# The last token tile's shared network moved behind the experts, as two experts of half its inner width

### What does this kernel compute?

```python
x = x + tanh(g_xattn[0]) * xattn(layernorm(x), itok, ctx, ctx, ctx)
# ffn, on h = layernorm(x):
scores = softmax(h @ gate_weight.T)              # 64 experts, 3 of 8 groups, top 6
buf = zeros((E * C, H)).at[slot].set(h[tok])     # C = 192 rows per expert, the last one shared by the overflow
out = einsum(silu(buf @ Wg[e].T) * (buf @ Wu[e].T), Wd[e])   # M = 352
y = sum over six of out[slot] * topk_w
shared = silu(h @ Sg.T) * (h @ Su.T) @ Sd.T      # MS = 704 = 2 * 352
x = x + tanh(g_ffn[0]) * (y + shared)
```

### What was edited?

The shared network leaves out the last token tile: the fourth group has three tiles (`tiles_in`), so 384 columns. That tile passes instead through two further experts (numbers 64 and 65), whose weights are the halves of the shared network and stand in the same arrays; they have 128 rows, loaded straight from `x1_rows`, and their down products add up in one bank, which is added to `fb`'s last tile. The tile's x1 is copied to `out` in DRAM. The first expert's rows are turned after two of the last group's down tiles, and the routing's steps and list products stand earlier. Gate and up of an expert are ordered anew: the 128 tile and the 96 tile together (`expert_pair`), then the other 128 tile (`expert_single`); ScalarE and VectorE work on the pair with one instruction. The weight splits are two chunks in place of four. Of the overflow products 12 stand ahead of the last expert's last part. Cut to its core:

```diff
+DEFER = 2
-MT = [P, P, M - 2 * P]
+MT = [P, M - 2 * P, P]
+NSH = NTOK - 1
-        GU_CHUNKS = [(k * 2 * M, 2 * M, P) for k in range(KH)]
+        GU_CHUNKS = [(c * 4 * M, 4 * M, P) for c in range(2)]
+        def tiles_in(g):
+            return GROUP if g + 1 < NGRP else GROUP - 1
+        HOT_STEPS = (0, 2, 4, 6, 7, 8, 9, 10, 12, 14, NTOK)
+        def sums(i, lo):
+            return PS[:, 2:4, lo:lo + CAP] if i == 0 else PS[:, 6:8, lo:lo + CAP]
...
 sync
+            sp.dma_start(out_tiled[:, NTOK - 1, :], x1_tiled[:, NTOK - 1, 0:H]).then_inc(s_st[GROUP - 1], 16)
...
+                sp.dma_start(xg[:, par, 0, 0:H], x1_tiled[:, NTOK - 1, H:2 * H]).then_inc(s_xv[par], 16)
+            load_gu(E, 0)
             store_last(E - 4, 0)
             load_d(E - 1, 1)
+            load_deferred_rows(E, 0)
+            load_gu(E + 1, 1)
+            store_last(E - 3, 1)
+            load_d(E, 0)
+            load_deferred_rows(E + 1, 1)
+            store_last(E - 2, 0)
+            load_d(E + 1, 1)
...
 scalar, an expert's step (VectorE's answers to it)
-                    keep_x_lo(e - 1, q, 2)
-                    hi_act(e - 1, q, 1)
-                    hi_gu(e + 1, q, 0)
-                    silu(e - 1, 2)
-                    hi_gu(e + 1, q, 1)
-                    hi_act(e - 1, q, 2)
-                keep_x_lo(e, par, 0)
-                    hi_gu(e + 1, q, 2)
-                silu(e, 0)
-                    hi_gu(e + 1, q, 3)
-                hi_act(e, par, 0)
-                    hi_x(e + 1, q)
-                hi_d(e, par, 0)
-                    rows_out(e - 1, q)
-                hi_d(e, par, 1)
-                keep_x_lo(e, par, 1)
-                hi_d(e, par, 2)
-                silu(e, 1)
+                    keep_x_lo(e - 1, 2)
+                    hi_d(e - 1, q, 2)
+                    silu(e - 1, 1)
+                        hi_gu(e + 1, q, 0)
+                keep_x_lo(e, 0)
+                    hi_act(e - 1, q, 1)
+                    hi_gu(e + 1, q, 1)
+                keep_x_lo(e, 1)
+                    hi_x(e + 1, q)
+                silu(e, 0)
+                hi_d(e, par, 0)
+                hi_d(e, par, 1)
+                    rows_out(e - 1, q)
+                hi_act(e, par, 0)
...
 tensor, the last group of the shared network
-            lists(4)
-            lists(5)
+            lists(8, 9, 10)
             gate_up(3, 1)
-            lists(6)
+            lists(11, 12)
             gate_up(3, 2)
-            lists(7)
+            lists(13, 14)
             gate_up(3, 3)
-            lists(8)
+            lists(15)
             gate_up(3, 4)
-            lists(9)
             gate_up(3, 5)
-            turn_x(0, 0)
-            downs(3, nothing)
+            downs(3, lambda q: turn_x(0, 0) if q == 0 else None)
...
 tensor, an expert
-            def expert_gate_up(e, par, m):
...
-                for u in range(2):
-                    for k in range(KH):
-                        mm(PS[0:r, b0 + u, 0:2 * CAP], w_part(par, 0, lo, r),
-                           xT[:, par, k, :, :].rearrange("p t n -> p (t n)"), start=(k == 0), stop=False)
-                        last = mm(PS[0:r, b0 + u, 0:CAP], w_part(par, 1, lo, r), xT[:, par, k, 0, :],
-                                  start=False, stop=(k == KH - 1))
+            def expert_pair(e, par):
+                pe.wait_ge(s_xlo, e + 1)
+                if later(e):
+                    pe.wait_ge(s_cg, 3 * e - 2)
+                for u in range(2):
+                    if u == 1:
+                        if later(e):
+                            pe.wait_ge(s_cg, 3 * e)
+                        else:
+                            pe.wait_ge(s_res, NSH - 1)
+                    for k in range(KH):
+                        if u == 0 and k % 2 == 0:
+                            pe.wait_ge(s_wglo, 2 * e + k // 2 + 1)
+                        wh, wl = expert_weights(e, par, u, k, 0)
+                        of_hi(e, par, 2 + 4 * u, k, MT[0], wh, first=(k == 0))
+                        of_lo(e, par, 2 + 4 * u, k, MT[0], wl, last=(k == KH - 1))
+                        wh, wl = expert_weights(e, par, u, k, 1)
+                        if k == 0:
+                            of_hi(e, par, 3 + 4 * u, k, MT[1], wh, first=True)
+                            of_lo(e, par, 3 + 4 * u, k, MT[1], wl)
+                        else:
+                            of_lo(e, par, 3 + 4 * u, k, MT[1], wl)
+                            last = of_hi(e, par, 3 + 4 * u, k, MT[1], wh, last=(k == KH - 1))
+                    last.then_inc(s_cgu, 1)
+            def expert_single(e, par):
+                pe.wait_ge(s_cg, 3 * e + 2)
...
             def stepC(e, par, back=True, more=True):
-                expert_gate_up(e, par, 0)
+                expert_pair(e, par)
                 if more:
                     turn_x(e + 1, 1 - par)
                 if back:
                     expert_down(e - 1, 1 - par)
-                expert_gate_up(e, par, 1)
-                expert_gate_up(e, par, 2)
+                expert_single(e, par)
...
 tensor, the end
-            stepC(E - 1, 1, more=False)
-            expert_down(E - 1, 1)
-            keep_warm(7, 22)
+            stepC(E - 1, 1)
+            stepC(E, 0)
+            expert_pair(E + 1, 1)
+            deferred_down(E, 0)
             pe.wait_ge(s_opp, 1)
             pe.wait_ge(s_llo, 1)
-            for i in range(NTOK):
+            pe.wait_ge(s_cg, 3 * (E + 1) + 1)
+            over_tiles(range(12))
+            expert_single(E + 1, 1)
+            over_tiles(range(12, NTOK))
+            deferred_down(E + 1, 1)
...
 gpsimd, the last adds
+                if r == 7:
+                    pool.wait_ge(s_vo, 1)
```

More of the change, by code:

```diff
@@ L46 @@
 E, M = 64, 352
-MT = [P, P, M - 2 * P]
+DEFER = 2
+MT = [P, M - 2 * P, P]
+MO = [0, 2 * P, P]
+MD = [0, 2, 1]
 CAP = 192
@@ L251, in build @@
         last_p = c_("last_p", [2 * E, 2, H], F32R)
-        fb = sb("fb", [P, NTOK, H], F32, at=xs_at)[0]
-        d_ = region(raw_at)
+        fb = sb("fb", [P, NTOK, H], F32, at=parts_at)[0]
+        d_ = region(xrow_at)
         over_p = d_("over_p", [2 * E, NTOK, P], F32R)
-        assert 8 * NTOK * P <= 4 * WE
+        assert NTOK * P <= GROUP * H and NTOK * H <= 2 * WE
         PS = ctx.enter_context(nc.psum_tensor("PS", [P, 8, H], F32))
@@ L415, in load_gu @@
             def load_gu(e, par):
-                wait_apart(sp, s_wglo, 0 if isinstance(e, int) and e < 2 else KH * (e - 1))
+                wait_apart(sp, s_wglo, 0 if isinstance(e, int) and e < 2 else 2 * (e - 1))
                 o = par * WE
@@ L695, in _ @@
                         keep_h(m + 2)
+                    if g == 2 and 2 <= m < 5:
+                        hot_ids(2 * m - 3)
+                    if g == 3 and m < 3:
+                        hot_ids(11 + 2 * m)
                     hi_actB(g, m)
@@ L701, in _ @@
                         over_copy(m - 2)
[L702 to L705, removed]
+                    if g == 2 and 1 <= m < 5:
+                        hot_ids(2 * m - 2)
+                    if g == 3 and m < 2:
+                        hot_ids(12 + 2 * m)
                 if g + 1 < NGRP:
@@ L774, in stepC @@
                 if back:
[L775 to L791 removed]
+                    keep_x_lo(e - 1, 2)
+                    hi_d(e - 1, q, 2)
+                    silu(e - 1, 1)
+                    if more:
+                        hi_gu(e + 1, q, 0)
+                keep_x_lo(e, 0)
+                if back:
+                    hi_act(e - 1, q, 1)
+                if more:
+                    hi_gu(e + 1, q, 1)
+                keep_x_lo(e, 1)
                 if more:
                     hi_x(e + 1, q)
+                silu(e, 0)
                 hi_d(e, par, 0)
+                hi_d(e, par, 1)
                 if back:
                     rows_out(e - 1, q)
[L797 to L800 removed]
+                hi_act(e, par, 0)
             act.wait_ge(s_gu, 6 * NGRP)
[L803 to L804 removed]
+            hi_gu(0, 0, 0)
+            hi_gu(0, 0, 1)
+            hi_gu(1, 1, 0)
             hi_x(0, 0)
[L806 to L807 removed]
             stepC(0, 0, back=False)
@@ L814, in _ @@
             stepC(E - 2, 0)
-            stepC(E - 1, 1, more=False)
[L816 to L822, removed]
+            stepC(E - 1, 1)
+            stepC(E, 0)
+            keep_x_lo(E, 2)
+            hi_d(E, 0, 2)
+            silu(E, 1)
+            keep_x_lo(E + 1, 0)
+            hi_act(E, 0, 1)
+            for q in range(GROUP):
+                act.wait_ge(s_st[q], 16 * NGRP)
             act.wait_ge(s_twice, 16)
@@ L825, in _, with keep_over @@
                                  ACT.Copy).then_inc(s_ophi, 1)
-            rows_out(E - 1, 1)
+            keep_x_lo(E + 1, 1)
+            silu(E + 1, 0)
+            hi_d(E + 1, 1, 0)
+            hi_d(E + 1, 1, 1)
+            hi_act(E + 1, 1, 0)
             act.wait_ge(s_ll, 64)
```

(216 more changed lines are left out.)

144 lines of the change are left out of this document (68 added, 76 removed).

### Where does the old version spend its time?

One profiled execution on the slowest core, in us unless ns is written; L12 is line 12 of the kernel. 1 busy time (PEld: TensorE's weight loads), 2 busy tenths in 40 slices (PEclk: granted clock), 3 DMA queues, 4 the chain that ended last, 5 costly groups with the idle time before them and its releaser, 6 DMA issues.

```text
span 1142.2 us, 22615 instructions
## 1 busy us (share of the span) xinstructions
PE 1077.8 (94%) x6420; PEld 955.2 (84%) x6421; DVE 928.0 (81%) x1991; ACT 729.1 (64%) x1403; POOL 472.0 (41%) x362
## 2 busy tenths in 40 slices
PE   3999989999999699999999999999999999999981
PEld 3788866688788589999999999999999999999981
DVE  7778753367676479999999999999999999999961
ACT  3222234132244278888888888888888888888851
POOL 4454320000000135565555645546556555565433
PEclk9999999999999899999999999999999999999996
DMA  4463236120150568898988988889899898998738
GB/s 179 126 212 119 101 114 222 37 74 1 47 185 30 176 222 273 265 282 273 270 270 267 283 276 261 277 266 283 273 264 280 273 273 275 270 277 277 206 50 147
DMA packets 67937, 235.82 MB, mean 206 GB/s; under 512 B 12319, under 2 KB 12447, under 8 KB 59006
## 3 DMA queue, kind: packets, MB, share of 16 engines
q1 hardware_dynamic: 38942, 165.44, 42.6%
q0 software_dynamic: 28960, 69.96, 25.4%
HBM read 193.34 MB, written 48.36 MB: 212 GB/s over the span
## 4 chain that ended last, share of the span: by engine, by line
PE 84%; DVE 2%; DMA 2%; ACT 1%; issue 1%; POOL 1%; SPq 0%; POOLq 0%; ACTq 0%; DVEq 0%
PE PS L1702 25%; PE PS L1704 12%; PE PS L1720 12%; PE PS L1723 8%; PE PS L1550 5%; PE PS L1625 4%; PE PS L1539 3%; PE PS L1541 3%; PE PS L1540 3%; PE PS L1404 2%; PE PS L1406 2%; PE PS L1405 2%; PE PS L1513 1%; DMA xg<-token_rows,gtok 1%; PE PS L1555 1%
## 5 line engine op out<-in xcount | busy, mean ns | idle before, releaser
L1702 PE MATMUL PS<-xT,parts 128*128 128x384 f32 (+1 forms) x1536 | 431.1, 352 | 1.0 <-DVE guC L1311 1.0
L1704 PE MATMUL PS<-xT,parts 128*128 128x192 f32 (+1 forms) x1536 | 385.9, 251 | 0.0
L569 POOL DMA_INDIRECT out<-ot,tokc x128 | 225.1, 1759 | 273.8 <-ACT ot L767 212.7
L1702 PEld LDWEIGHTS PS<-xT,parts 128*128 128x128 f32 (+1 forms) x1536 | 274.7, 179 | 11.2 <-DVE guC L1311 1.3
L1704 PEld LDWEIGHTS PS<-xT,parts 128*128 128x128 f32 (+1 forms) x1536 | 278.4, 181 | 2.8
L1284 DVE TENSOR_TENSOR parts<-raw,parts 128x704 fp32r<-128x704 f32 x256 | 226.5, 886 | 4.6 <-ACT parts L722 0.2
L560 POOL DMA_INDIRECT xg<-token_rows,gtok x128 | 164.8, 1288 | 113.0 <-issue 46.4
L722 ACT ACTIVATE parts<-raw 128x704 fp32r<-128x704 f32 x256 | 199.0, 779 | 0.0
L1720 PE MATMUL PS<-parts,actC 128*128 128x512 f32 (+1 forms) x576 | 169.4, 402 | 0.3 <-DVE actC L1324 0.3
L746 ACT ACTIVATE xlC<-PS 128x384 f32<-128x384 f32 (+1 forms) x192 | 92.6, 483 | 61.3 <-PE PS L1704 61.2
L1290 DVE TENSOR_TENSOR parts<-raw,parts 128x512 fp32r<-128x512 f32 (+1 forms) x192 | 130.3, 679 | 0.1
(11 more groups left out here) (224 smaller groups left out, 1755.4 us busy)
## 6 DMA issues: line engine op xcount, KB each, us to landing
raw<-wgu SPq DMA_DIRECT2D x64, 1408.0 KB, 6.3
raw<-wdA SPq DMA_DIRECT2D x64, 512.0 KB, 4.8
raw<-wdB SPq DMA_DIRECT2D x64, 192.0 KB, 6.8
raw<-ctxT SPq DMA_DIRECT2D x4, 1024.0 KB, 9.9
token_rows<-x_rows SPq DMA_DIRECT2D x1, 4096.0 KB, 22.9
xrow<-x_rows SPq DMA_DIRECT2D x16, 256.0 KB, 3.1
out<-xrow SPq DMA_DIRECT2D x16, 256.0 KB, 3.3
out<-fb POOLq DMA_DIRECT2D x8, 512.0 KB, 12.1
```

What stands on the lines that cost most here:

```text
L569: pool.indirect_dma_start(out, bass.IndirectOffsetOnAxis(ap=tokc[0:n, e, c:c + 1], axis=0), ot[0:n, par, c, :], None, bounds_check=T - 1, ...
L1702: mm(PS[0:r, b0 + u, 0:2 * CAP], w_part(par, 0, lo, r), xT[:, par, k, :, :].rearrange("p t n -> p (t n)"), start=(k == 0), stop=False)
L1704: last = mm(PS[0:r, b0 + u, 0:CAP], w_part(par, 1, lo, r), xT[:, par, k, 0, :], start=False, stop=(k == KH - 1))
```

### How long did it take before?

| | |
|---|---|
| time, median of 3 | 1143.77 us |
| the profiled execution's own time | 1143.91 us |
| its span | 1142.2 us |
| granted TensorE clock, mean | 0.983 |
| TensorE busy | 1077.8 us (94%) |
| VectorE busy | 928.0 us (81%) |
| ScalarE busy | 729.1 us (64%) |
| TensorE's share of the chain that ended last | 84% |

### What was predicted before the run?

TensorE was taken to bound the kernel nearly everywhere the change acts. The terms summed as 1143.8 - 11 - 10 - 13 + 5, about 1115 us, range 1106 to 1128.

### Faster or slower?

The kernel now needs 1.5% less time.

The kernel after took 1126.41 us (median of four runs, 1124.4 to 1127.92) against 1144.11 of the kernel before on the same chip (1141.26 to 1145.23): a ratio of 0.9848, 95% interval 0.9822 to 0.9874. That is 17.7 us or 1.5% less; forecast were 29, and the time lies in the range given, 1.6 us inside its upper end. The profiled execution took 1124.4 us, its span is 1122.7.

The account below looks back on a forecast made before the run.

Parts of the forecast that it names:

- 21 us less ahead of the experts: Ahead of the experts: 11 us from fewer columns and down matmuls in the last group, 10 from closing TensorE's idle hole.
- 13 less in their loop: Experts' loop: lo, lo, hi, hi order brings wide pairs from 0.29 to about 0.265 us; 0.2 per expert, 13 in all.
- 5 more at the end: Tail: two deferred experts need some 16 us of TensorE, partly hidden, and delay the overflow products; 5 us more.
- a closed hole: TensorE's near-idle stretch, 374 to 384 us: later turn and earlier slot lists should close nearly 10 us.
- saving 11 us ahead of the experts: Last group: 132 gate and up matmuls at 384 columns give about 7 us, 17 dropped down matmuls 4.
- The way to slower that was named: Each expert: new ScalarE and VectorE order makes TensorE wait about 0.7 us; time about 1173 us; slower given 0.05.

### Why was the prediction right in its direction and too large by 11 us?

The forecast was 1115 us from three terms: 21 us less ahead of the experts, 13 less in their loop, 5 more at the end. Measured, from one profiled execution of each kernel: 23.4 less, 4.9 less, 10.6 more, together 17.7, as much as the median time fell (1144.11 to 1126.41). The range held, but by 1.6 us: two of the three terms missed, and both in the same direction.

**The main cause of the gain is the stretch ahead of the experts, and in it the later turn.** TensorE used to wait 9.8 us for the first expert's gathered rows, which it has to turn (transpose), with the down products that it could have done queued behind the wait. With the one line that moves the turn, and nothing else, the kernel before went from 1143.75 to 1133.86 us, and the stretch ahead of the experts became 8.6 us shorter. With all of the change but the deferral of the last token tile the time was 1128.32 us, and the stretch was 12.9 us shorter than before: the first gather goes out 6.0 us earlier than with the turn alone, counted from the shared network's first product, and the 2 us of waiting that the turn alone left are gone, with the slow clock behind them (a granted 0.83 over ten microseconds). This fits the lists of slots made one block earlier, which were not tried by themselves. The forecast of a closed hole held.

**The deferral itself, which gives the change its name, is nearly a wash.** The forecast had it saving 11 us ahead of the experts; it saved 10.5 (a gate matmul of the last group fell from 0.23 to 0.17 us, and 17 down matmuls went). But against the kernel without it the last adds begin 7.3 us later behind the 64 experts, so that about 3 us of the 17.7 are its own; the times, 1128.32 without it and 1126.41 with it, do not separate the two kernels.

**The term that failed most is the loop: 13 us were forecast, 4.9 came.** The mechanism is borne out: a hi matmul (384 columns) with 128 weight columns takes 0.198 us behind a lo matmul (192 columns) and 0.174 behind another hi one, which fits weights that load during the matmul ahead. The Trainium skill (TensorE: Matmul & The Clock Gate, LDWEIGHTS) gives a weight load as the columns divided by 1.2, in nanoseconds, so 107 for 128 columns and 80 for 96; behind an 88 ns matmul an estimate by that page leaves 19 ns in the open in the first case and nothing in the second. The trace comes near it: 24 ns, and 0.176 us for the hi matmul with 96 columns behind the same lo matmul. The size was wrong, because the forecast let the new order put all eight hi matmuls of 128 weight columns in the pair (an expert's 128 tile and 96 tile, done together) behind a hi one. Three of the eight still stand behind a lo one: the first of each expert, which follows the expert before, and the second in the gate and in the up half, since the diff keeps hi, lo, hi, lo at the first `k` of each half. Five gain 24 ns: 0.12 us per expert, 7.7 us in all. Putting hi, lo, hi, lo back at every `k` cost just that (the loop 7.8 us longer, 1133.52 us). The rest of the new step costs back 2.9: with that plain order an expert takes 10.97 us against 10.93 before, and the stretch also holds the first deferred expert's turn (0.35 us). Of the 0.04 us per expert the down products have 0.02, and the 48 gate and up matmuls the other 0.02, half a nanosecond each; why they are slower is open.

**The end was forecast 5 us longer and is 10.6.** The forecast counted TensorE's work and not the order of the splits on VectorE and ScalarE. By TensorE's timeline the 10.6 us lie in three places. The down products of expert 63 end 7.2 us behind its gate and up in place of 4.2, as 3.3 us of the first deferred expert stand between. The overflow products, with which the last adds begin, start 14.2 us behind these in place of 7.5: 5.5 of the 14.2 they wait for the splits of their operands, which stand in the queues among the deferred experts' own. And TensorE, idle for that long, goes on at a granted clock of 0.50, the 1.2 GHz level, for 3.5 us, so that the first add follows after 3.4 us in place of 2.5. With those splits moved forward the first of the last adds went out 5.2 us sooner behind the last of the 64 experts' gate and up, which shows that their order held it. The new order of the expert's step has a price of its own at the end, seen only without the deferral: there the last down product waits 1.8 us for the last part of its own weights, which is split late, and the next 2.9 us run at the lower clock, so that the last adds begin 3.3 us later than before. With the deferral the first deferred expert's work fills that place and TensorE does not wait in it. What was forecast rightly here is that the adds run to the end at their own pace: 28.7 us before, 28.6 to 29.2 in the five other kernels.

**The way to slower that was named, a wait of TensorE in each expert, did not happen.** Under the new order of ScalarE and VectorE, TensorE is busy 599.81 of 600 us between 480 and 1080 us; the missing 0.19 us are one wait in the first deferred expert, behind the loop.

### What carries over to other kernels?

Where an engine stands in front of a transfer with work behind it that does not need it, look at the order of its queue first: here one moved line gave 9.9 us, more than the redistribution of a whole tile. Work that is moved to the tail can delay what stands behind it in every queue that it joins, so follow the operands of whatever starts the last transfers, not only the busiest engine. And a gain per instruction is to be multiplied by the instructions that really get the new neighbour.

### What did the runs show of the hardware that was not expected?

A short wait can cost more than its length, and its length alone does not tell whether it does. TensorE waited 2.02 us for the first expert's rows in the kernel before with the turn moved alone, and 1.81 us in the last expert of the kernel after without the deferral; each time its granted clock had been 1.0 (2.4 GHz), and in what followed it was 0.83 over ten microseconds and 0.50 (1.2 GHz) over 2.9. Behind the 9.8 us of the kernel before it was 0.57 over six. But behind 1.94 us in the loop of the kernel with the overflow splits moved forward it stayed 1.00 over the next 10.4, and behind 2.56 us ahead of the overflow products of the kernel before it stayed 1.00 as well (the third number from the end of the second line):

```profile
1110.98 7.70 PE L1757 MATMUL PS<-last_p,over_p 128*128 128x512 f32 x32 [2.56 <-DVE last_p L1391]
...
1111.00:1114.00 3.00, 3.00 (x13) 2.45 (x14) 1.38 (x2) 1.61 (x3) 0.53 (x1) 1.00 0.00 0
```

At the same place in the kernel after without the deferral the wait was 2.72 us, and the clock 0.63 over the next three. What decides between the two is not shown here. Where the clock falls it is part of the price of a late operand: in the tail of the kernel after 24 overflow products took 7.67 us behind the wait of 5.54 us, at 0.50 for the first 3.5, and 5.83 us at 1.00 where the wait was 0.92 us.

Eight accumulating transfers of 512 KB from GpSimd needed 28.6 to 29.2 us from the first issue to the end in six profiled executions, one of each kernel, although they were issued within 6.5 us in the kernel before and within 11.6 in the kernel after. Their pace, not the spacing of their issues, sets the time from the first one to the end.
